# Keys and values of three layers by seven products instead of eight, joined by VectorE

## The chip, the cores and the metric
One core of a Trainium2 chip. The metric is device time in microseconds of one execution of the whole program, median over runs; the profile comes from one further execution, and its times are microseconds from the first instruction.

## What is computed
A decoder of four layers over x (128 x 256), float32. Three of its layers attend to one long context of 12544 rows of 256 (`ctx_1024`). The part that this document is about:

```python
# layer 1 and 3: 16 heads of 16; layer 2: 16 heads of 64
k1 = ctx @ L1_Wk.T + L1_bk;   v1 = ctx @ L1_Wv.T
k3 = (ctx @ L3_Wk.T + L3_bk); v3 = ctx @ L3_Wv.T     # keys then masked
v2 = (ctx @ L2_Wv).reshape(12544, 16, 64)
s0 = (layernorm(x) @ L0_Wq) @ L0_Wk.T @ ctx.T / 16   # scores of layer 0
```
The rest (attention over these keys, experts, a state space layer) follows the preparation and isn't touched.

## The kernel before, in words
`prepare_context` walks the context in GRP=14 groups of GC=7 chunks of P=128 rows (GW=896 columns when turned, HB=448 a half). Groups 0 to 2 (LATE=3) are short: they make only KEPT=3 of the 7 wide value chunks of layer 2; the others are made in a later stage (`l1_state_space`). Groups 3 to 13 are long, 3 to 12 in a hardware loop.

Each engine has its own program, and semaphores order them. In a group:
- TensorE works through `plan`, steps in turn in two pairs of PSUM banks (`work`): scores `s0`; key tiles `k1` 0 and 1, `k3` 0 and 1 (weights stationary, 448 context columns moving); narrow values `v1`, `v3` in fours and threes of chunks (context stationary, 256 weight columns); wide values `v2`, one chunk a step (512 weight columns, twice). The inner dimension is 256, so each result is two matmuls (KT=2); the profile shows a float32 matmul as two records. Ahead of the last step `turn_group` transposes the next group's context into the banks `turn`.
- VectorE takes scores (maximum, then a copy), keys (bias, and mask for `k3`) into `kf`, and every other `v2` chunk; ScalarE takes the narrow values and the other `v2` chunks. Both copy `turn` to `ctxT`, two pieces each.
- A key tile is split into three bfloat16 parts: ScalarE makes the high part (L845), GpSimd subtracts (L870), ScalarE makes the middle (L847), GpSimd the low part (L872). `kf` and `kparts` have two buffers.
- SP issues all DMAs in the order of its program, each behind a `hold`: load of the next group's context and mask, store of `ctxT`, of the fill row, of the parts of four key tiles, of narrow values (`vst`), of `v2` chunks 0 to 2 or 3 (`v2st`), of the rest. One buffer each for `ctxT`, `vst`, `v2st`.
- `STEPS_AT` places 12 small state steps (ScalarE exp L403, VectorE L413) in each long group.

## Time and profile before
| | |
|---|---|
| time, median of 3 runs | 2906.66 us (2901.69 to 2910.8) |
| profiled execution | 2907.48 us, span 2905.8 us |
| TensorE busy | 2746.8 us, 95% |
| VectorE, ScalarE, GpSimd busy | 1634.0, 1484.1, 650.5 us |
| last copy of the preparation | starts at 732.05 us |
| TensorE's mean granted clock | 0.966 |

The preparation is the first quarter of the span. Busy shares of one group of it, and the times from one instruction to the next, say more than these sums.

### The profile page before, as it was taken

The page shows a single profiled execution, that of the slowest core. Times are in us where ns is not written, and L with a number is a line of the kernel's source. Part 1 is how long each engine was busy: PE and PEld are TensorE (multiplying, and loading weights), DVE is VectorE, ACT ScalarE, POOL GpSimd, SP SyncE. Part 2 cuts the span into 40 slices and gives each one's busy share as a digit, 9 for nine tenths or more (in the row PEclk, how much of TensorE's full clock was granted, in tenths as well). Part 3 has the DMA queues.
Part 4 walks back from the last instruction along what each step waited for, and adds up shares of the span by engine and source line. Part 5 has one row for each costly group of instructions (what it writes and reads, how often), then busy time and mean ns, then how long its engine had stood idle before and what let it go on. Part 6 is the DMA issues. An engine that isn't in the chain of part 4 may idle for free. (4 is left out here: it accounts for less than half of the span.)

```text
span 2905.8 us, 66686 instructions
## 1 busy us (share of the span) xinstructions
PE 2746.8 (95%) x24069; PEld 1870.5 (64%) x24069; DVE 1634.0 (56%) x3578; ACT 1484.1 (51%) x2400; POOL 650.5 (22%) x390
## 2 busy tenths in 40 slices
PE   8999999999898899999989999999999799999889
PEld 5555555555768466666556666666666685666688
DVE  3233323323153777887737676767777518888532
ACT  2333333333341588888336666666666334666521
POOL 3332232232000000000005656656565000000000
PEclk9999999999999799999999999999999898999989
DMA  7888888888835999997631222222222384566455
GB/s 246 278 271 263 249 271 257 249 271 241 263 100 180 419 407 393 398 392 285 228 127 59 71 71 71 65 71 71 66 70 89 116 246 121 152 166 158 135 192 180
DMA packets 331565, 578.28 MB, mean 199 GB/s; under 512 B 79792, under 2 KB 265976, under 8 KB 325752
## 3 DMA queue, kind: packets, MB, share of 16 engines
q1 hardware_dynamic: 331408, 576.06, 59.9%
q8 instruction: 114, 1.87, 0.3%
q14 instruction: 43, 0.35, 0.0%
HBM read 394.96 MB, written 181.04 MB: 198 GB/s over the span
## 5 line engine op out<-in xcount | busy, mean ns | idle before, releaser
L1845 POOL TENSOR_TENSOR l2x_sums<-l2x_sums,all_S 128x768 f32<-128x768 f32 (+1 forms) x195 | 405.9, 2082 | 202.7 <-ACT all_S L2167 194.4
L2034 DVE TENSOR_TENSOR l2x_tops<-l2x_scores,l2x_tops 128x768 f32<-128x768 f32 (+1 forms) x208 | 224.8, 1081 | 193.4 <-PE l2x_scores L1908 181.9
L1892 PE MATMUL l2x_key_bank<-ahead_ctx,early_nat_out 128*64 128x512 f32 (+1 forms) x1488 | 318.1, 548 | 0.0
L702 PE MATMUL prep_work<-prep_wv,prep_ctxT 128*128 128x512 f32 x688 | 302.4, 594 | 0.4
L1466 ACT ACTIVATE l3x_pT<-l3x_turned 128x896 f32<-128x896 f32 x224 | 197.7, 916 | 148.2 <-PE l3x_turned L1316 143.2
L1215 ACT ACTIVATE all_S<-all_S,l1x_negmax 128x896 f32<-128x896 f32 x224 | 233.2, 1043 | 44.4 <-DVE l1x_negmax L1151 26.1
L2053 DVE TENSOR_TENSOR all_S<-all_S,l2x_minus 128x1024 f32<-128x1024 f32 x224 | 233.3, 1080 | 17.1 <-PE l2x_minus L1941 17.1
L1058 PE MATMUL l1x_turned<-all_ident,all_S 128*128 128x128 f32 x1568 | 220.3, 281 | 11.8 <-ACT all_S L1215 10.4
L702 PEld LDWEIGHTS prep_work<-prep_wv,prep_ctxT 128*128 128x128 f32 x688 | 128.8, 190 | 156.4 <-issue 145.6
L2167 ACT ACTIVATE all_S<-all_S 128x1024 f32<-128x1024 f32 x224 | 211.4, 957 | 34.3 <-DVE all_S L2053 34.3
L1923 PEld LDWEIGHTS l2x_out<-all_S,l2x_values 128*64 128x64 f32 x3136 | 183.4, 140 | 68.5 <-issue 68.3
L2162 ACT COPY all_S<-l2x_scores 128x1024 f32<-128x1024 f32 x224 | 200.0, 904 | 36.1 <-PE l2x_out L1923 35.5
L1058 PEld LDWEIGHTS l1x_turned<-all_ident,all_S 128*128 128x128 f32 x1568 | 174.1, 144 | 51.5 <-issue 39.1
L1923 PE MATMUL l2x_out<-all_S,l2x_values 128*64 128x128 f32 x3136 | 196.7, 278 | 7.6 <-ACT all_S L2167 7.6
L870 POOL TENSOR_TENSOR prep_kf<-prep_kf,prep_kparts 128x896 f32<-128x896 f32 x56 | 105.5, 1884 | 436.1 <-ACT prep_kparts L845 436.1
L1138 DVE CUSTOM_DVE_ANT_0 all_S<-l1x_scores,l1x_bias 128x448 f32<-128x448 f32 x304 | 181.8, 620 | 24.9 <-PE l1x_scores L1047 21.1
L1391 DVE TENSOR_REDUCE l3x_rowmax<-l3x_scores 128x1 f32<-128x448 f32 x304 | 180.0, 617 | 22.8 <-PE l3x_scores L1308 21.7
L708 PE MATMUL prep_work<-prep_T_v,prep_ctxT 128*128 128x256 f32 x784 | 181.8, 383 | 6.8 <-ACT prep_st_v L748 6.7
L744 DVE COPY prep_st_v<-prep_work 128x1024 f32<-128x1024 f32 x50 | 61.2, 1225 | 221.6 <-PE prep_work L702 221.6
L708 PEld LDWEIGHTS prep_work<-prep_T_v,prep_ctxT 128*128 128x128 f32 x784 | 146.2, 190 | 54.5 <-ACT prep_st_v L748 31.5
L695 PE MATMUL prep_work<-prep_ctxT,prep_T_k 128*128 128x448 f32 x448 | 177.5, 539 | 0.0
L1908 PE MATMUL l2x_scores<-l2x_q_cur,l2x_keys 64*128 64x128 f32 x2240 | 158.6, 283 | 3.0 <-ACT all_S L2162 3.0
(692 smaller groups left out, 4539.2 us busy)
## 6 DMA issues: line engine op xcount, KB each, us to landing
l1x_bias<-in_fside_Bx16xSxS_dram SPq DMA_DIRECT2D x112, 896.0 KB, 7.3
scratch_k<-prep_kparts SPq DMA_DIRECT2D x84, 672.0 KB, 3.3
l1x_k_half<-scratch_k SPq DMA_DIRECT2D x32, 1568.0 KB, 9.9
l2x_values<-scratch_v SPq DMA_DIRECT2D x112, 256.0 KB, 2.7
scratch_k<-prep_kparts SPq DMA_DIRECT2D x56, 448.0 KB, 5.1
scratch_v<-prep_st_v SPq DMA_DIRECT2D x11, 2048.0 KB, 9.3
scratch_v<-prep_st_v SPq DMA_DIRECT2D x14, 1536.0 KB, 7.2
l2x_values<-scratch_v SPq DMA_DIRECT2D x112, 192.0 KB, 2.5
```

What stands on the lines that cost most here:

```text
L702: last = nc.tensor.matmul(w[:, h, :], ctxT[:, k, j * P:(j + 1) * P], wv2[:, k, h * 512:(h + 1) * 512], start=(k == 0), stop=(k == KT - 1))
L708: last = nc.tensor.matmul(w[:, (c - j) // 2, (c - j) % 2 * D:(c - j) % 2 * D + D], ctxT[:, k, c * P:(c + 1) * P], wT[what][:, k, :], start ...
L1058: last = nc.tensor.transpose(turned_ps[c % 2][:, i * P:(i + 1) * P], com.S[:, (c * GC + i) * P:(c * GC + i + 1) * P], com.ident[:, :])
L1215: nc.scalar.activation(s, s, ACT.Exp, bias=negmax[:, 0:1], scale=1.0, accum_out=rowsum[:, c:c + 1]).then_inc(exp_done, 1)
L1466: nc.scalar.activation(pT[c % ring][:, :], turned_ps[c % 2][:, 0:GW], ACT.Exp).then_inc(exp_done, 1)
L1845: nc.gpsimd.tensor_tensor(sums[odd][:, 0:n], sums[odd][:, 0:n], in_memory(u), ALU.add).then_inc(added, 1)
L1892: last = nc.tensor.matmul(key_bank(h == 0, u)[half * VW:(half + 1) * VW, 0:n], wk_cur[h % 2][:, k, :], ahead.piece[u // 2][:, k, c:c + n], ...
L1923: last = nc.tensor.matmul(out_ps[row:row + VW, :], values[m % SLOTS][:, i, :], com.S[:, k * P:(k + 1) * P], start=(k < 2), stop=(k >= CH - 2))
L2034: nc.vector.tensor_tensor(by_halves(tops[:, :], u), by_halves(scores_ps[u % 2][:, :], u), by_halves(tops[:, :], u), ALU.max).then_inc(maxe ...
L2053: nc.vector.tensor_tensor(part, part, minus_ps.unsqueeze(1).to_broadcast([P, blocks_of(u), P]), ALU.add).then_inc(shifted, 1)
L2162: nc.scalar.copy(in_memory(u).rearrange("p (a n) -> p a n", a=2), by_halves(scores_ps[u % 2][:, :], u)).then_inc(stored, 1)
L2167: nc.scalar.activation(in_memory(u), in_memory(u), ACT.Exp).then_inc(exp_done, 1)
```

## The change
Every pair of a 2 x 2 block product is made by Strassen's scheme in Winograd's form: 7 products and 15 sums for 8 products and 4. A pair is the two halves of the 896 columns (keys) or two neighbouring chunks (values: 1+2, 3+4, 5+6; chunk 0 is left over and made as before). `v1` and `v3` are the two column blocks of one pair.

- A group is now: wide values of chunk 0, scores, narrow values of chunk 0, then units: `k1`, narrow (pairs 0 and 1), narrow (pair 2), `k3`, `wide` 0, and in long groups `wide` 1 and 2. A unit is seven products, in the order P1 P5 P6 P7 P2 P3 P4, each into one of four banks, whose roles turn from unit to unit.
- ScalarE copies P1 to SBUF (`first_sum`). VectorE joins in seven additions: BOTH, OTHER, THIRD, CORNER (a result), FIRST, RIGHT, LEFT (results). CORNER frees the next unit's first bank.
- GpSimd makes four sums of the halves of `ctxT` and four of its chunks in every group, and once those of the wide weights; VectorE makes once those of the other weights.
- Scores: VectorE takes the maximum, ScalarE then the copy. In the last group they come at the very end, since part of `S` holds sums until then.
- ScalarE takes chunk 0's values, high parts of `k1` in the first narrow unit, of `k3` in `wide` 0, middle parts of `k3` in unit 5 or the last; GpSimd does two first subtractions, then two last. The mask stays in bytes and is multiplied into both `k3` tiles after the unit. On SP the narrow store and the mask's load come before the parts of `k3`. `powers` has 6 buffers for 12.

Added lines that matter (what they replace is in the functions above; `lhs` and `rhs` of a product are slices or sums):
```diff
+        self.powers = [ph.sb(f"powers{i}", [P, P]) for i in range(self.n // 2)]
...
+        short = [("k1", 0), ("narrow", 0), ("narrow", 1), ("k3", 0), ("wide", 0)]
+        plan = short + [("wide", 1), ("wide", 2)]
+        WIDE = ((0, KEPT), (KEPT, GC))
+        PLAIN, STEPS = 3, 7
+        STEPS_AT = {("wide", 0): range(0, 6), ("wide", 1): range(6, 12)}
         LAST_STEPS = states.total - (GRP - 1 - LATE) * states.n
...
+                    store_parts(g, 0)
+                    n = units.index(("narrow", 1))
+                    hold(sp, held, plain_taken, g * PLAIN + narrow_at(g))
+                    hold(sp, held, combined, done(g, n, LEFT))
                     for n in ("v1", "v3"):
                         sp.dma_start(scr.v[n][:, :, bass.ds(g * GC, GC), :].rearrange("h p c e -> p h c e"),
                                      vst[n][:, :, :, :]).then_inc(narrow_stored, 16)
+                    if not is_last(g):
+                        hold(sp, held, masked, g * KT + KT)
+                        load_mask(g + 1)
+                    store_parts(g, 1)
+                    for i, (c0, c1) in enumerate(WIDE[0:1] if len(units) == len(short) else WIDE):
+                        n = units.index(("wide", 2 * i))
+                        hold(sp, held, combined, done(g, n, LEFT))
                         sp.dma_start(scr.v["v2"][:, :, bass.ds(g * GC + c0, c1 - c0), :].rearrange("h p c e -> p h c e"),
                                      v2st[:, :, c0:c1, :]).then_inc(wide_stored[i], 16)
...
+                    pe.wait_ge(turn_copied["v"], g * 2 + 4)
+                    if not started:
+                        pe.wait_ge(wide_loaded, 16)
+                    else:
+                        pe.wait_ge(combined, done(g, 0, 0) - 2)
+                    for h in range(2):
+                        for k in range(KT):
+                            last = nc.tensor.matmul(work[:, A + h, :], ctxT[:, k, 0:P], wv2[:, k, h * 512:(h + 1) * 512],
+                                                    start=(k == 0), stop=(k == KT - 1))
+                    last.then_inc(work_full, 1)
+                    def query_scores():
+                        for h in range(2):
+                            for k in range(KT):
+                                last = nc.tensor.matmul(work[:, B + h, 0:HB], qfT[:, k, :],
+                                                        ctxT[:, k, h * HB:(h + 1) * HB],
+                                                        start=(k == 0), stop=(k == KT - 1))
+                        last.then_inc(work_full, 1)
+                    pe.wait_ge(turn_copied["s"], g * 2 + 4)
+                    if started:
+                        pe.wait_ge(combined, done(g, 0, 0))
+                    if not is_last(g):
+                        query_scores()
+                    pe.wait_ge(plain_taken, g * PLAIN + 1)
+                    for m, v in enumerate(("v1", "v3")):
+                        for k in range(KT):
+                            last = nc.tensor.matmul(work[:, DD, m * D:(m + 1) * D], ctxT[:, k, 0:P], wT[v][:, k, :],
+                                                    start=(k == 0), stop=(k == KT - 1))
+                    last.then_inc(work_full, 1)
+                    for i, unit in enumerate(units):
+                        n = n0 + i
+                        if unit == ("k1", 0):
+                            pe.wait_ge(keys_summed, g + 1)
+                            if not started:
+                                pe.wait_ge(weights_summed, 3)
+                                pe.wait_ge(wide_summed, 1)
+                        if unit == ("narrow", 0):
+                            pe.wait_ge(chunks_summed, g + 1)
+                        one, five, six, seven = roles(i, units)
+                        if i:
+                            pe.wait_ge(combined, done(g, i - 1, CORNER))
+                        elif not is_last(g):
+                            pe.wait_ge(plain_taken, g * PLAIN + 2)
+                        product(unit, one, "11", "11")
+                        if i:
+                            pe.wait_ge(combined, done(g, i - 1, FIRST))
+                        else:
+                            pe.wait_ge(plain_taken, g * PLAIN + narrow_at(g))
+                        product(unit, five, 0, 0)
+                        if i:
+                            pe.wait_ge(combined, done(g, i - 1, RIGHT))
+                        product(unit, six, 1, 1)
+                        if i:
+                            pe.wait_ge(combined, done(g, i - 1, LEFT))
+                        product(unit, seven, 2, 2)
+                        if i == len(units) - 1 and not is_last(g):
                             turn_group(g + 1)
+                        pe.wait_ge(first_copied, n + 1)
+                        product(unit, one, "12", "21")
+                        pe.wait_ge(combined, done(g, i, BOTH))
+                        product(unit, six, 3, "22")
+                        pe.wait_ge(combined, done(g, i, OTHER))
+                        product(unit, five, "22", 3)
+                    if is_last(g):
+                        pe.wait_ge(combined, done(g, len(units) - 1, LEFT))
+                        query_scores()
...
+                    def take_top():
+                        dve.wait_ge(work_full, scored(g, units))
+                        nc.vector.tensor_reduce(com.mx0[:, bass.ds(g, 1)], work[:, B:B + 2, 0:HB],
+                                                mybir.AxisListType.XY, ALU.max).then_inc(top_taken, 1)
+                    if not is_last(g):
+                        take_top()
+                    for i, unit in enumerate(units):
+                        last_unit = i == len(units) - 1 and not is_last(g)
+                        n = columns(unit)
+                        first, both, other = (shaped(unit, t[:, 0:n]) for t in (first_sum, both_sum, other_sum))
+                        one, five, six, seven = roles(i, units)
+                        def add_to(out, b, sum_so_far, row=None):
+                            product = shaped(unit, work[:, b, 0:n])
+                            if unit[0][0] == "k" and row is not None:
+                                nc.vector.scalar_tensor_tensor(out=out, in0=product, scalar=bk[unit[0]][:, row:row + 1],
+                                                               in1=sum_so_far, op0=ALU.add, op1=ALU.add
+                                                               ).then_inc(combined, 1)
+                            else:
+                                nc.vector.tensor_tensor(out, product, sum_so_far, ALU.add).then_inc(combined, 1)
+                        dve.wait_ge(first_copied, n0 + i + 1)
+                        dve.wait_ge(work_full, full(g, i, P6))
+                        if i or not (isinstance(g, int) and g == 0):
+                            dve.wait_ge(combined, done(g, i - 1, LEFT) if i else done(g, 0, 0))
+                        add_to(both, six, first)
+                        dve.wait_ge(combined, done(g, i, BOTH))
+                        add_to(other, five, both)
+                        dve.wait_ge(work_full, full(g, i, P7))
+                        dve.wait_ge(combined, done(g, i, OTHER))
+                        add_to(both, seven, both)
+                        wait_for_room(dve, g, unit)
+                        add_to(place(unit, 1, 1), seven, other, 1)
+                        if last_unit:
+                            t0, t1, _, _ = turned_last(units)
+                            take_turned(dve, nc.vector.tensor_copy, g + 1, t0, full(g, i - 1, P4))
+                            take_turned(dve, nc.vector.tensor_copy, g + 1, t1, full(g, i, P2))
+                        dve.wait_ge(work_full, full(g, i, P2))
+                        add_to(place(unit, 0, 0), one, first, 0)
+                        dve.wait_ge(work_full, full(g, i, P3))
+                        add_to(place(unit, 0, 1), six, other, 0)
+                        dve.wait_ge(work_full, full(g, i, P4))
+                        dve.wait_ge(combined, done(g, i, THIRD))
+                        add_to(place(unit, 1, 0), five, both, 1)
+                        if unit[0] == "k3":
+                            for t, step in enumerate((RIGHT, LEFT)):
+                                dve.wait_ge(combined, done(g, i, step))
+                                nc.vector.tensor_tensor(kf[t][:, :], kf[t][:, :], mask[:, :], ALU.mult).then_inc(masked, 1)
+                        if isinstance(g, int) and g == LATE - 1 and unit == ("narrow", 1):
                             states.vector_front(dve)
+                        for step in steps_at(g, unit):
+                            states.vector_step(dve, g - LATE, step)
+                    if is_last(g):
+                        take_top()
...
+                    act.wait_ge(wide_stored[0], g * 16 + 16)
+                    act.wait_ge(work_full, filled(g) + 1)
+                    nc.scalar.copy(v2st[:, :, 0, :], work[:, A:A + 2, :].rearrange("p b (h e) -> p (b h) e", e=64)
+                                   ).then_inc(plain_taken, 1)
+                    if not is_last(g):
+                        take_scores()
+                    act.wait_ge(narrow_stored, g * 32 + 32)
+                    act.wait_ge(work_full, filled(g) + narrow_at(g))
+                    for m, n in enumerate(("v1", "v3")):
+                        last = nc.scalar.copy(vst[n][:, :, 0, 0:16],
+                                              work[:, DD, m * D:(m + 1) * D].rearrange("p (h e) -> p h e", e=16))
+                    last.then_inc(plain_taken, 1)
+                    for i, unit in enumerate(units):
+                        n = columns(unit)
+                        last_unit = i == len(units) - 1 and not is_last(g)
+                        act.wait_ge(work_full, full(g, i, P1))
+                        if i:
+                            act.wait_ge(combined, done(g, i - 1, FIRST))
+                        elif not (isinstance(g, int) and g == 0):
+                            act.wait_ge(combined, done(g, 0, 0) - 2)
+                        nc.scalar.copy(first_sum[:, 0:n], work[:, roles(i, units)[0], 0:n]).then_inc(first_copied, 1)
+                        if unit == ("narrow", 0):
+                            take_high(0)
+                            take_high(1)
+                        if last_unit:
+                            take_turned(act, nc.scalar.copy, g + 1, turned_last(units)[2], full(g, i - 1, P4))
+                        if last_unit:
+                            take_turned(act, nc.scalar.copy, g + 1, turned_last(units)[3], full(g, i, P4))
+                        if unit[0] == "narrow":
+                            take_middle(unit[1])
+                        if unit == ("narrow", 1) and isinstance(g, int) and g == LATE - 1:
+                            states.scalar_front(act)
+                        if unit == ("wide", 0):
+                            take_high(2)
+                            take_high(3)
+                            if not isinstance(g, int):
                                 act.wait_ge(states.rate_ready, KT)
                                 act.wait_ge(states.steps_step, 3)
+                        for step in steps_at(g, unit):
+                            states.scalar_step(act, g - LATE, step)
+                        if unit == units[min(5, len(units) - 1)]:
+                            take_middle(2)
+                            take_middle(3)
...
+                    take_rest(0)
+                    take_rest(1)
+                    take_low(0)
+                    take_low(1)
+                    take_rest(2)
+                    take_rest(3)
+                    take_low(2)
+                    take_low(3)
```

## Rows read from the trace of the kernel before
**Rows 1.** Windows view: us, busy us by engine, clock, DMA share, GB/s.
```profile
199.00:253.00 54.00, 53.63 (x168) 30.28 (x167) 17.42 (x26) 18.85 (x39) 15.07 (x8) 1.00 0.85 260
```
**Rows 2.** TensorE's timeline, long group: start, us, instructions and their number.
```profile
199.11 3.17 PE L695 MATMUL prep_work<-prep_ctxT,prep_T_k 128*128 128x448 f32 x8
202.12 3.62 PE L708 MATMUL prep_work<-prep_T_v,prep_ctxT 128*128 128x256 f32 x16
205.57 3.17 PE L695 MATMUL prep_work<-prep_ctxT,prep_T_k 128*128 128x448 f32 x8
...
223.95 21.08 PE L702 MATMUL prep_work<-prep_wv,prep_ctxT 128*128 128x512 f32 x48
244.86 1.69 PE L661 MATMUL prep_turn<-all_ident,prep_ctx_nat 128*128 128x128 f32 x14
246.39 3.60 PE L702 MATMUL prep_work<-prep_wv,prep_ctxT 128*128 128x512 f32 x8
249.83 3.17 PE L695 MATMUL prep_work<-prep_ctxT,prep_qfT 128*128 128x448 f32 x8
252.83 3.17 PE L695 MATMUL prep_work<-prep_ctxT,prep_T_k 128*128 128x448 f32 x8
```
**Rows 3.** TensorE's timeline, the start of the preparation.
```profile
19.96 3.17 PE L695 MATMUL prep_work<-prep_ctxT,prep_T_k 128*128 128x448 f32 x8
...
144.21 2.04 PE L695 MATMUL prep_work<-prep_ctxT,prep_T_k 128*128 128x448 f32 x5
```
**Rows 4.** VectorE's timeline, the end of the preparation.
```profile
732.05 1.23 DVE L744 COPY prep_st_v<-prep_work 128x1024 f32<-128x1024 f32 x1 [5.12 <-PE prep_work L702]
```
**Rows 5.** Groups by line and shape, whole span: VectorE; busy us, mean ns.
```profile
L2053 DVE TENSOR_TENSOR all_S<-all_S,l2x_minus 128x768 f32<-128x768 f32 x112 | 106.1, 948 | 0.0
...
L2513 DVE TENSOR_TENSOR l0f_h<-l0f_lin,l0f_h_act 128x512 f32<-128x512 f32 x9 | 6.2, 691 | 30.5 <-ACT l0f_h_act L2479 30.5
...
L3172 DVE TENSOR_TENSOR all_x<-l1a_y,all_x 128x256 f32<-128x256 f32 x1 | 0.4, 425 | 2.5 <-PE l1a_y L3128 2.5
```
**Rows 6.** VectorE's timeline, the head of a long group.
```profile
251.17 0.62 DVE L780 CAST prep_mask<-prep_mask_u 128x896 f32<-128x896 uint8 x1
251.82 0.68 DVE L783 TENSOR_SCALAR prep_fill_tile<-prep_mask,prep_fill_value 3x896 bf16<-3x896 f32 x1
253.14 1.09 DVE L799 TENSOR_REDUCE all_mx<-prep_work 128x896 f32 x1 [0.64 <-PE prep_work L695]
254.14 1.08 DVE L800 COPY all_S<-prep_work 128x896 f32 x1
```
**Rows 7.** Groups by line and shape, 0 to 760 us: the other engines.
```profile
L870 POOL TENSOR_TENSOR prep_kf<-prep_kf,prep_kparts 128x896 f32<-128x896 f32 x56 | 105.5, 1884 | 436.1 <-ACT prep_kparts L845 436.1
...
L845 ACT CAST prep_kparts<-prep_kf 128x896 bf16<-128x896 f32 x56 | 52.5, 938 | 162.5 <-DVE prep_kf L809 119.7 <-DMA scratch_k<-prep_kparts 23.3 <-DVE prep_kf L811 19.4
...
L413 DVE SCALAR_TENSOR_TENSOR all_k_rev<-prep_powers,prep_weight,all_k_rev 128x128 f32<-128x128 f32 x128 | 36.4, 347 | 0.0
L744 ACT COPY prep_st_v<-prep_work 128x1024 f32<-128x1024 f32 x36 | 36.4, 1012 | 146.3 <-PE prep_work L702 146.3
...
L727 ACT COPY prep_ctxT<-prep_turn 128x512 f32<-128x512 f32 x14 | 8.2, 585 | 23.3 <-PE prep_work L702 11.9 <-PE prep_turn L661 11.3
```
**Rows 8.** Windows view: key parts being stored, then mostly narrow values.
```profile
318.00:323.00 5.00, 4.68 (x17) 2.66 (x16) 0.95 (x1) 2.19 (x5) 3.44 (x2) 1.00 1.00 367
341.00:350.00 9.00, 9.00 (x22) 3.99 (x21) 3.82 (x8) 3.36 (x10) 0.00 (x0) 1.00 1.12 233
```
**Rows 9.** TensorE's timeline after the preparation: two idle spells.
```profile
735.77 5.33 PE L1058 MATMUL l0x_turned<-all_ident,all_S 128*128 128x128 f32 x28 [3.83 <-ACT all_S L1215]
743.37 4.97 PE L1080 MATMUL l0x_out<-l0x_v_half,l0x_pT 128*128 128x256 f32 x14 [2.27 <-DMA l0x_v_half<-in_ctx_dram]
...
748.94 3.19 PE L1080 MATMUL l0x_out<-l0x_v_half,l0x_pT 128*128 128x256 f32 x14
```
**Rows 10.** Windows view: the clock in the first of them.
```profile
738.00:740.00 2.00, 1.85 (x9) 1.48 (x8) 1.09 (x1) 2.00 (x4) 0.00 (x0) 0.50 0.93 201
```

More of the change, by code:

```diff
@@ L508, in steps_at, with roles @@
+        PLAIN, STEPS = 3, 7
+        STEPS_AT = {("wide", 0): range(0, 6), ("wide", 1): range(6, 12)}
+        LAST_STEPS = states.total - (GRP - 1 - LATE) * states.n
+        assert KEPT == 3 and 0 < LAST_STEPS <= states.n
+        P1, P5, P6, P7, P2, P3, P4 = range(1, 8)
+        BOTH, OTHER, THIRD, CORNER, FIRST, RIGHT, LEFT = range(1, 8)
+        def roles(i, units):
+            return ROLES[(i - (len(units) - 1)) % 3]
+        def steps_at(g, unit):
             if isinstance(g, int) and g < LATE:
@@ L524, in each_group, with done @@
+        def done(g, n, step):
+            return (units_before(g) + n) * 7 + step
         def each_group(engine, one):
```

405 lines of the change are left out of this document (213 added, 192 removed).

## The prediction
> **What bounds the kernel now.** I read the row of windows first. In a steady group of the preparation TensorE is busy 53.63 of 54 us at granted clock 1.00; VectorE works 17.4, ScalarE 18.9, GpSimd 15.1 us, and the DMA engines are at 0.85 [rows 1]. So TensorE sets the pace, and DMA is the next bound. The timeline of TensorE gives the price of each block, start to start: a key tile 3.01 (four matmuls of 448 columns, 0.75 each), 16 records of 256 columns 3.45 (0.43 a matmul), a wide chunk 3.44 (0.86 a matmul), the turning of the next group 1.53; `k1` to the next `k1` is 199.11 to 252.83, 53.7 us [rows 2]. The same view of the start has the first `k1` at 19.96 and that of group 3 at 144.21: the three short groups take 41.4 us each [rows 3]. VectorE's last copy ends at 733.3 [rows 4].
>
> **What goes from TensorE.** A unit has 7 products in place of 8: key tiles 14x0.375=5.26 for 6.0, first narrow unit 7x0.86=6.03 for 6.9, the second 3.02 for 3.45, each wide unit 6.03 for 6.9. The odd chunk costs what it did (3.44 and 1.72), scores 3.0, turning 1.5. A long group sums to 3.44+3.0+1.72+5.26+6.03+3.02+5.26+18.1+1.53=47.4, a short one to 35.3. If TensorE stayed full, that would give 11x6.3+3x6.1, some 85 us less a longer start. What takes it back are orders, so I walk a group through.
>
> **Prices of the new work.** VectorE joins with 7 additions a unit, PSUM plus SBUF: 0.69 at 512 columns, 0.43 at 256 [rows 5], 0.62 at 448 between them, 0.05 more with a bias. VectorE starts 0.31 after TensorE's block is over (252.83 to 253.14); an instruction that waits for the one before starts 0.03 after its end, one that doesn't starts 0.08 before it [rows 6]. ScalarE's copy of one bank is 0.59, its conversion of 896 columns 0.94, GpSimd's subtraction 1.88 [rows 7]. GpSimd's 4 sums of 448 and 4 of 384 columns are not shown; by 2.1 ns a column 0.94 each, at most 1.88 each.
>
> **Inside the units.** Product 6 ends 3x0.86=2.58 into a wide unit, then 0.31, four additions (BOTH, OTHER, THIRD, CORNER) 2.74, and 0.1 for the handover to TensorE, which no row of mine shows alone (0.03 within an engine, 0.31 the other way): the next unit's first product may start at 5.7, TensorE gets there at 6.03. Keys: 5.2 against 5.26. So a wide or key unit hides its additions, the key unit barely. Only the 256-column unit is late, 3.4 for 3.0. The two mask products after `k3` (896 columns, 1.08 each by the slope of [rows 5]) hold BOTH of the next unit to 23.6, and cost 0.5; the six state steps behind `wide` 0 and 1 (0.27 each, 0.35 less the 0.08) cost 0.2.
>
> **The long group**, in us from its first `k1` product; each time is the later of what the instruction needs, plus the prices above. `k1`: product 6 ends at 2.25, BOTH starts 2.55, OTHER 3.2, THIRD 3.85, CORNER ends 5.1, FIRST 5.7, RIGHT 6.3, LEFT 6.9. ScalarE converts the two high parts 6.9 to 8.7; GpSimd has both first subtractions before both last ones, so 7.9 to 11.7, then 11.7 to 13.6 and 13.6 to 15.5. First narrow unit 5.3 to 11.3, second to 14.5 (it waits 0.06 for CORNER and a little in its middle), `k3` from 14.6, joined 21.5, masked 22.6 and 23.6. `wide` 0 from 19.9: BOTH 23.6 for 22.7, P4 ends 26.0, LEFT 28.1, steps to 29.8. `wide` 1 from 26.4: BOTH 29.7, LEFT 34.3, steps to 36.0. `wide` 2 from 32.6: BOTH 36.0, CORNER 38.7, two turned copies, FIRST 40.5, LEFT 41.7, while TensorE does P7, the turning, P2, P3 and P4 to 40.4. Next group: odd wide chunk 40.6 to 44.0 (needs FIRST), scores to 47.0, narrow chunk to 48.7. The maximum comes now before the copy and on another engine: 47.3 to 48.4, ScalarE's copy to 49.3, then `k1`: 49.4. GpSimd's key sums start at 41.1 when the last turned copy is in; 4x0.94 gives 45, twice that 48.7: hidden either way, and the chunk sums behind them are wanted only 5.3 later.
>
> But the odd chunk is copied at the head of the group into `v2st`, which must have been stored, and that store stands on SP behind the `k3` parts, whose middle parts ScalarE makes only in `wide` 1. On SP's queue the narrow store and the mask load have been moved ahead of the `k3` parts. DMA: `k1` parts, 3.67 MB at the 367 GB/s of such a burst, 14.8 to 24.7; narrow values 9 us (233 GB/s) to 33.7 [rows 8]; `k3` parts ready at 33.3 and 35.2, sent to 41.9; wide store (1.57 MB) to 46.3, landed 46.9. ScalarE wanted it at 44.3. Its copy ends 47.9, narrow chunk 49.7, `k1` at 49.8, and 0.3 before P5: 50.1. I add 0.3 for small waits the walk leaves out: L=50.4 (48 if all but TensorE's sum is hidden, 53 if DMA is a tenth slower), against 53.7. Behind ScalarE's wait for the store stand the copy of the scores and of the narrow chunk; TensorE waits for both, VectorE for TensorE, GpSimd has its sums done.
>
> The Trainium skill, "SBUF — State Buffer", section "Who interferes with whom", says that a VectorE instruction with two SBUF inputs and a GpSimd instruction that reads SBUF block each other for a whole instruction. Here that touches the mask products and the state steps; no row of mine shows such a pair side by side. In the walk only the second six steps (34.3 to 36.0) meet GpSimd (33.3 to 35.2), by 0.9; by that rule L would be up to 51.3, without it 50.4.
>
> **The short group.** `wide` 0 is here the last unit, and ScalarE's program has both turned copies ahead of the high parts of `k3`, the second of them behind P4. `wide` 0 starts at 19.9, P4 ends 27.7; turned copy 28.0 to 28.6; high parts to 30.3; GpSimd 29.6 to 33.3; middle parts to 34.3; low parts 33.3 to 35.2 and to 37.1. TensorE meanwhile has finished the odd wide chunk (31.6) and scores (34.6), and waits: the narrow chunk needs the bank that ScalarE empties, ScalarE waits for the wide store, SP holds that behind the second `k3` part. Parts 36.4 to 43.8, wide store to 48.2, landed 48.8. Copy 49.8, narrow 51.6, `k1` at 51.7, 0.3 for P5: 52.0. TensorE has then stood 15 us. After the 3.83 us that it stands at the end of the preparation its clock is granted at 0.50, and after 2.27 us 14 records take 4.97 instead of 3.19 [rows 9, 10]: 1.8 us more here. With the table load and state front once, S=54.0 (51 if the clock stays and DMA is quicker, 57 if slow), against 41.4. The wait that takes the place of the hidden store comes three times.
>
> **Start and end.** Group 0: odd chunk 16.9 to 20.3, scores 23.3, maximum 24.7, copy 25.6, `k1` at 25.7 for 19.96; GpSimd's sums of weights and keys lie under that. Last group: no turning, P4 at 38.6, LEFT 40.1, scores now at the very end: 43.1, maximum 44.5, copy 45.5. DMA's rest and the first load of the next stage shift alike. Twelve `powers` fewer, the `mask` left in bytes (one 0.62 conversion a group less on an engine with time) and the moved mask load cost nothing: VectorE idles there.
>
> **Sum**: 25.7+3x54.0+10x50.4+45.5=737.2, against 733.3: 3.9 us more. The profiled execution is 2907.48 (span 2905.8), 0.8 over the median of the runs, 2906.66. Forecast 2911.
>
> **Rivals.**
> 1. The early groups' stall is short and the long groups run nearly at TensorE's pace: S=51, L=48.5: 25.7+153+485+45.5=709.2, 24 less, 2883. For it: TensorE's sum of 47.4, and GpSimd, ScalarE and VectorE all have room. Against: the store's landing is after the wish by 2.6 us in the walk. With S at 54 it decides from L=49.1 down.
> 2. The ring through DMA binds the long groups: `k1` parts, narrow values, `k3` parts, wide store, odd chunk, `k1` again. With L=52.5 and S=55: 25.7+165+525+45.5=761, 28 more, 2935. For it: DMA already at 0.85 of the time, and the narrow stretch runs only at 233 GB/s. With S at 54 it decides from L=50.9 up.
> 3. The change does only what its count says and TensorE stays full: 25.7+106+474+45.5=651, 82 less, 2825. Against: the order of the stores in the short groups.
> 4. VectorE is the bound: with additions of 0.85 in place of 0.69 the corner comes at 6.4 in place of 5.7 and each wide unit loses 0.35, keys 0.5: L=52.5 again, 2932. Against: [rows 5] shows sizes at a constant slope.
>
> **How the numbers follow.** Forecast 0.36 (its own range 2900 to 2920), rival 1 0.24, rival 2 0.25, rival 3 0.05, rival 4 0.10. A measurement of this kernel can tell about 0.3%, 8.7 us. Faster: rivals 1 and 3, 0.29; slower: 2 and 4, 0.35; the same 0.36. The range takes in rivals 1, 2 and 4 with what bounds S and L: 2880 to 2942.
>
> **What would show it.** TensorE idle some 15 us three times before the narrow products of groups 1, 2 and 3, released by ScalarE's `v2st` copy, that one by DMA of scratch_v; clock below 1 behind each. `k1` to `k1` 52 to 56 us in short groups, 50 to 51 in long ones. PE busy down by about 85 us in the preparation; VectorE's additions 0.62 to 0.69. I am wrong if the wide store lands before ScalarE asks in short groups, or if long groups are over 51.5 or under 49.

## The result, and the profile after

The changed kernel takes 2927.98 us (median of 5 runs, 2920.8 to 2932.45), the kernel before 2906.66 (5 runs, 2900.37 to 2910.8): a ratio of 1.0077, interval 1.0057 to 1.0097. It is slower by 21 us, where 4 were forecast. That lies outside the range that the forecast gave itself (2900 to 2920) and inside the wide one that takes in the rivals (2880 to 2942). The profiled execution has a span of 2923.4 us.

First the windows view of the changed kernel: three us at the end of the first stall, a short group, a long group and the whole preparation. The columns are as in [rows 1]: the stretch, its length, busy us of TensorE, its weight loads, VectorE, ScalarE and GpSimd, the clock, the DMA share, GB/s.

```profile
88.00:91.00 3.00, 2.20 (x5) 1.84 (x6) 0.00 (x0) 1.56 (x2) 0.00 (x0) 0.50 1.01 370
...
92.37:148.10 55.73, 39.36 (x124) 23.09 (x122) 25.78 (x41) 13.05 (x19) 23.46 (x16) 0.84 0.71 212
...
254.54:305.19 50.65, 49.00 (x151) 26.49 (x150) 37.52 (x67) 17.86 (x33) 23.69 (x16) 1.00 0.90 275
...
16.00:758.00 742.00, 660.48 (x2012) 361.69 (x2009) 501.32 (x873) 235.86 (x418) 336.50 (x228) 0.96 0.83 251
```

A long group is 50.65 us here for 53.7 in [rows 1, 2], and TensorE is busy for 49.0 of it. A short group is 55.73 for 41.4 in [rows 3], and TensorE is idle for 16.4 of it. VectorE's work in a long group went from 17.4 to 37.5 us, GpSimd's from 15.1 to 23.7.

TensorE's timeline of the changed kernel: start, us, engine, line, operation, tiles, shape and number; in brackets the idle time just before and what ended it. L758 is the odd wide chunk, L765 the scores, L779 the narrow chunk, L716 the key products (the two bare `prep_ctxT,prep_T_k` ones open `k1`), L707 the turning.

```profile
22.66 5.58 PE L758 MATMUL prep_work<-prep_wv,prep_ctxT 128*128 128x512 f32 x8 [5.67 <-DVE prep_ctxT L830]
28.07 3.17 PE L765 MATMUL prep_work<-prep_ctxT,prep_qfT 128*128 128x448 f32 x8
31.08 1.89 PE L779 MATMUL prep_work<-prep_T_v,prep_ctxT 128*128 128x256 f32 x8
35.94 1.07 PE L716 MATMUL prep_work<-prep_ctxT,prep_T_k 128*128 128x448 f32 x2 [2.97 <-ACT all_S L1010]
...
92.37 1.70 PE L716 MATMUL prep_work<-prep_ctxT,prep_T_k 128*128 128x448 f32 x2
...
122.05 3.67 PE L758 MATMUL prep_work<-prep_wv,prep_ctxT 128*128 128x512 f32 x8 [0.57 <-DVE prep_st_v L934]
125.56 3.17 PE L765 MATMUL prep_work<-prep_ctxT,prep_qfT 128*128 128x448 f32 x8
144.52 3.78 PE L779 MATMUL prep_work<-prep_T_v,prep_ctxT 128*128 128x256 f32 x8 [15.79 <-ACT prep_st_v L1015]
148.10 1.54 PE L716 MATMUL prep_work<-prep_ctxT,prep_T_k 128*128 128x448 f32 x2
...
254.54 0.92 PE L716 MATMUL prep_work<-prep_ctxT,prep_T_k 128*128 128x448 f32 x2
...
260.06 1.03 PE L736 MATMUL prep_work<-prep_T_v,prep_ctxT 128*128 128x256 f32 x4
...
290.81 1.69 PE L707 MATMUL prep_turn<-all_ident,prep_ctx_nat 128*128 128x128 f32 x14
...
295.81 3.70 PE L758 MATMUL prep_work<-prep_wv,prep_ctxT 128*128 128x512 f32 x8 [0.74 <-DVE prep_st_v L934]
299.35 3.17 PE L765 MATMUL prep_work<-prep_ctxT,prep_qfT 128*128 128x448 f32 x8
303.36 1.99 PE L779 MATMUL prep_work<-prep_T_v,prep_ctxT 128*128 128x256 f32 x8 [0.84 <-ACT prep_st_v L1015]
305.19 0.92 PE L716 MATMUL prep_work<-prep_ctxT,prep_T_k 128*128 128x448 f32 x2
...
701.15 3.67 PE L758 MATMUL prep_work<-prep_wv,prep_ctxT 128*128 128x512 f32 x8 [0.82 <-DVE prep_st_v L934]
708.48 3.11 PE L779 MATMUL prep_work<-prep_T_v,prep_ctxT 128*128 128x256 f32 x8 [3.66 <-ACT prep_st_v L1015]
```

The first `k1` comes at 35.94 for 19.96 in [rows 3]. The next ones are at 92.37, 148.10 and 203.62, so the three short groups take 56.4, 55.7 and 55.5 us; the stall before the narrow chunk is 15.99, 15.79 and 16.07. From 203.62 to the `k1` at 711.38 the ten long groups take 50.8 each on average: 50.9 the first, 50.65 the next eight, and 51.6 the one that ends with the head of the last group, where no scores stand between the odd chunk and the narrow one and TensorE waits 3.66 for the store. After a stall the eight narrow products stand at 3.78 (the clock is 0.50 in the window of 88 to 91), in a long group at 1.99.

Who holds whom is read from ScalarE's timeline between groups 1 and 2, and from SP's beside it (DMAs issued; start, us from first to last issue):

```profile
122.07 1.78 ACT L1001 CAST prep_kparts<-prep_kf 128x896 bf16<-128x896 f32 x2
125.01 0.94 ACT L1005 CAST prep_kparts<-prep_kf 128x896 bf16<-128x896 f32 x1 [1.16 <-POOL prep_kf L1102]
126.86 0.94 ACT L1005 CAST prep_kparts<-prep_kf 128x896 bf16<-128x896 f32 x1 [0.91 <-POOL prep_kf L1102]
143.46 1.01 ACT L1015 COPY prep_st_v<-prep_work 128x1024 f32<-128x1024 f32 x1 [15.67 <-DMA scratch_v<-prep_st_v]
```

```profile
128.75 5.41 SPq L617 DMA_DIRECT2D scratch_k<-prep_kparts  x6
134.28 1.19 SPq L644 DMA_DIRECT2D scratch_v<-prep_st_v  x1
135.59 3.09 SPq L603 DMA_DIRECT2D prep_ctx_nat<-in_ctx_dram  x1
```

ScalarE has the odd chunk in its banks at 125.6 and may not copy it: `v2st` still holds the values that SP stores only at 134.28, behind the `k3` parts (128.75). The store's end lets the copy start at 143.46, 9.2 us after its issue, and the context load of the next group, issued at 135.59, runs beside it. The view of waits over 16 to 760 us gives the total (engine, line, what it waited for; us, times, longest):

```profile
ACT prep_st_v L1015 <- DMA scratch_v<-prep_st_v: 115.6, 13, 15.9
...
PE prep_work L779 <- ACT prep_st_v L1015: 59.3, 13, 16.1
```

The start and the end of the preparation on VectorE. First its first turned copy before the change, then the changed kernel (its end compares with [rows 4], where the last copy began at 732.05):

```profile
15.72 1.51 DVE L727 COPY prep_ctxT<-prep_turn 128x512 f32<-128x512 f32 x2 [2.13 <-issue]
```

```profile
21.31 1.29 DVE L830 COPY prep_ctxT<-prep_turn 128x512 f32<-128x512 f32 x2 [6.12 <-DMA prep_bk<-in_L_xattn_bk_dram]
22.52 0.85 DVE L976 TENSOR_TENSOR all_xn<-prep_T_k 128x128 f32<-128x128 f32 x1
...
24.65 1.24 DVE L981 TENSOR_TENSOR all_S<-prep_T_k,all_xn 128x128 f32<-128x128 f32 x1
...
32.80 0.41 DVE L854 TENSOR_TENSOR prep_wq<-prep_T_v,prep_nat_v 128x256 f32<-128x256 f32 x1
...
33.73 1.07 DVE L916 TENSOR_REDUCE all_mx<-prep_work 128x1 f32<-128x896 f32 x1
...
758.29 0.17 DVE L1394 TENSOR_REDUCE l0x_negmax<-all_mx 128x1 f32<-128x14 f32 x1 [1.30 <-PEq L578]
```

That last instruction, the first of the next stage, stood at 734.19 before. So the preparation is 24.1 us longer. Behind it both kernels run the same code. In the ten profiled executions of this study (both kernels and the eight experiments) the span from that instruction to the end is 2159 to 2172 us; the kernel before is at the upper edge with 2171.6, the changed one at 2165.1. That part scatters by itself, and the preparation's 24.1 lies within the interval of the ratio (0.57% to 0.97% are 17 to 28 us). Below I give the time of this mark beside each ratio, since it sees the preparation alone.

Prices of the new work, by line and shape, 16 to 760 us (busy us, mean ns; they answer to [rows 5, 7]):

```profile
L1102 POOL TENSOR_TENSOR prep_kf<-prep_kf,prep_kparts 128x896 f32<-128x896 f32 x56 | 105.2, 1891 | 296.1 <-ACT prep_kparts L1001 296.1
...
L413 DVE SCALAR_TENSOR_TENSOR all_k_rev<-prep_powers,prep_weight,all_k_rev 128x128 f32<-128x128 f32 x128 | 44.1, 406 | 0.0
...
L934 DVE TENSOR_TENSOR prep_T_k<-prep_work,prep_T_k 128x512 f32<-128x512 f32 x50 | 34.6, 692 | 2.4
...
L849 POOL TENSOR_TENSOR prep_key_sums<-prep_ctxT 128x448 f32<-128x448 f32 x14 | 17.4, 1240 | 59.5 <-ACT prep_ctxT L830 59.5
```

The last thing to read is VectorE in a long group, the one that begins with `k1` at 659.80, at the two rounds of six state steps (L413) and at FIRST of the last unit:

```profile
688.07 1.75 DVE L413 SCALAR_TENSOR_TENSOR all_k_rev<-prep_powers,prep_weight,all_k_rev 128x128 f32<-128x128 f32 x6
...
694.18 2.38 DVE L413 SCALAR_TENSOR_TENSOR all_k_rev<-prep_powers,prep_weight,all_k_rev 128x128 f32<-128x128 f32 x6
...
700.32 0.68 DVE L934 TENSOR_TENSOR prep_st_v<-prep_work,all_S 128x512 f32<-128x512 f32 x1
```

Between the mask products (681.62) and this addition VectorE has no gap. GpSimd makes its last two low parts from 691.35 to 695.08: the first six steps run without it, the second six beside it and take 0.6 longer. The addition ends at 701.0 and releases the odd chunk at 701.15, before which TensorE was idle for 0.82.

### The profile page after: what moved, and what is told of

Read it like the earlier page. It is cut to its first block and busy times, and to the rows that moved or that the text cites. A ratio compares the mean times of both kernels' runs of the same rounds, so it can differ in the third digit from the quotient of the medians.

```text
span 2923.4 us, 67966 instructions
## 1 busy us (share of the span) xinstructions
PE 2691.7 (92%) x23857; PEld 1820.6 (62%) x23857; DVE 1909.2 (65%) x4128; ACT 1473.0 (50%) x2316; POOL 776.0 (27%) x506
## 5 line engine op out<-in xcount | busy, mean ns | idle before, releaser
L2412 ACT ACTIVATE all_S<-all_S 128x1024 f32<-128x1024 f32 x224 | 211.3, 956 | 34.4 <-DVE all_S L2298 34.4
L934 DVE TENSOR_TENSOR prep_T_k<-prep_work,all_S 128x512 f32<-128x512 f32 (+2 forms) x92 | 57.8, 628 | 158.5 <-PE prep_work L716 95.7
L2153 PEld LDWEIGHTS l2x_scores<-l2x_q_cur,l2x_keys 64*128 64x128 f32 x2240 | 139.5, 188 | 33.7 <-issue 31.6
L1371 ACT COPY l1x_pT<-l1x_turned 128x896 f32<-128x896 f32 x154 | 138.0, 896 | 44.5 <-PE l1x_turned L1303 44.5
L1033 ACT COPY all_S<-prep_work 128x512 f32<-128x512 f32 (+2 forms) x92 | 49.1, 534 | 216.8 <-PE prep_work L736 138.5
L2137 PEld LDWEIGHTS l2x_key_bank<-ahead_ctx,early_nat_out 128*64 128x64 f32 x1488 | 94.6, 136 | 99.1 <-issue 87.1
```

Of the source, the lines that this page charges most:

```text
L2137: last = nc.tensor.matmul(key_bank(h == 0, u)[half * VW:(half + 1) * VW, 0:n], wk_cur[h % 2][:, k, :], ahead.piece[u // 2][:, k, c:c + n], ...
L2153: last = nc.tensor.matmul(scores_ps[u % 2][:, c:c + P], keys[key_buffer(h % 2, u)][rows, i * P:(i + 1) * P], q_cur[h % 2][rows, :], start= ...
L2412: nc.scalar.activation(in_memory(u), in_memory(u), ACT.Exp).then_inc(exp_done, 1)
```

## The experiments

All eight start from the changed kernel. They ran on two other chips, where the kernel before had medians of 2899.79 and 2899.64; so ratios to the kernel before are compared, 1.0077 being that of the changed kernel.

**Experiment 1: the store of chunks 0 to 2 ahead of the `k3` parts on SP.** The parts of `k3` are issued behind the first wide store.

```
-                    store_parts(g, 1)
                     for i, (c0, c1) in enumerate(WIDE[0:1] if len(units) == len(short) else WIDE):
+                        if i:
+                            store_parts(g, 1)
...
+                    if len(units) == len(short):
+                        store_parts(g, 1)
```

> The store of wide values (chunks 0 to 2) goes to SP's queue ahead of the parts of k3, in short and long groups. Theory (TensorE's 16 us stalls in groups 1 to 3 come from ScalarE waiting for that store, which stands behind k3's parts): the store no longer waits for GpSimd's last low part nor for 2.75 MB; short groups fall from 55.9 to 47 to 49 us, long ones from 50.8 to about 50, the program from 2928 to about 2896 (2886 to 2904), under the kernel before. Rival (DMA as a whole is the bound, order does not matter): the parts come later instead, short groups stay over 54, the program within 5 us of 2928.

Measured: 2882.08 us, ratio 0.9944, interval 0.9923 to 0.9964; the mark at 716.56, 41.7 earlier than in the changed kernel. TensorE's timeline of this kernel:

```profile
77.07 3.78 PE L782 MATMUL prep_work<-prep_T_v,prep_ctxT 128*128 128x256 f32 x8 [5.32 <-ACT prep_st_v L1018]
80.65 1.70 PE L719 MATMUL prep_work<-prep_ctxT,prep_T_k 128*128 128x448 f32 x2
```

The stall fell from 16 to 5.3 us, the short groups from 56 to 44.2, 45.05 and 44.8 (47 to 49 were expected), the steady long ones from 50.65 to 50.13, where TensorE no longer waits for the store. One moved DMA turns the loss of 0.8% into a gain of 0.6%. The store is now issued 29.8 us after `k1` (66.24 less 36.49) in place of 41.9 (134.28 less 92.37), 12 us earlier, and the stall is shorter by nearly as much. Of the 41.7 us 33.7 are in the three short groups and 8.3 in the ten long ones; the start is 0.6 later.

**Experiment 2: VectorE's wait for the biases moved to their first use.**

```
-                dve.wait_ge(bias_loaded, 16 * 2 * (P // HEADS))
...
+                        if isinstance(g, int) and g == 0 and i == 0:
+                            dve.wait_ge(bias_loaded, 16 * 2 * (P // HEADS))
                         add_to(place(unit, 1, 1), seven, other, 1)
```

> VectorE waits for the key biases only before the first key addition of group 0, not ahead of its first copies of the turned context. Theory (of the 10 us that the start was longer than forecast, the greater part is this wait, and the clock that falls behind it): VectorE's first turned copy at 15.7 instead of 21.3, the first k1 product at 28 to 31 instead of 35.9, the program 5 to 8 us faster, about 2921. Rival (the start is set by VectorE's and GpSimd's sums, whatever the copies do): the first k1 product stays at 34 to 36 and the program at 2928.

Measured: 2919.35 us, ratio 1.0082, interval 1.0062 to 1.0101; the mark at 754.69, 3.6 earlier. VectorE's timeline of this kernel, at its weight sums:

```profile
15.46 1.51 DVE L830 COPY prep_ctxT<-prep_turn 128x512 f32<-128x512 f32 x2 [0.80 <-issue]
...
17.82 0.28 DVE L977 TENSOR_TENSOR prep_q0T<-prep_T_k 128x128 f32<-128x128 f32 x1
18.14 1.24 DVE L979 TENSOR_TENSOR prep_q0T<-prep_q0T,prep_T_k 128x128 f32<-128x128 f32 x1
```

The first copy is back at 15.46 (before: 15.72), `k1` comes at 29.86, 6.1 earlier, and the lead is still 5.6 at the first steady long group (248.97 for 254.54). Of it 3.6 is left at the mark, where 5 to 8 were expected: 2.1 are lost ahead of the last group's narrow chunk, where TensorE waits 5.15 for the store instead of 3.66. 3.6 us are 0.12%, less than the interval, so the ratio can't show it. That the bias wait made the start late is shown; that it matters to the whole is not.

**Experiment 3: GpSimd's sums wait for VectorE's weight sums.**

```
                 pool.wait_ge(wT_in_psum, 5)
+                pool.wait_ge(weights_summed, 3)
```

> GpSimd starts its sums only when VectorE has made all its sums of the weights, so the two never work side by side at the start. Theory (VectorE's sums with both operands in SBUF and GpSimd's sums block each other for whole instructions): VectorE's twelve sums, 22.5 to 33.2 us beside GpSimd, take 3.5 to 4.5 us in all, each of 128 columns 0.28 to 0.30 instead of up to 1.24, GpSimd's of 448 columns 1.13 or less instead of 1.2 to 1.3. Rival (the sums are long by themselves, waits from step to step): they still take over 8 us. The whole time is not the question: 2925 to 2935.

One run: 2926.58 us, the mark at 757.03, 1.3 earlier. VectorE's timeline of this kernel:

```profile
20.49 1.29 DVE L830 COPY prep_ctxT<-prep_turn 128x512 f32<-128x512 f32 x2 [6.27 <-DMA prep_bk<-in_L_xattn_bk_dram]
21.70 0.28 DVE L976 TENSOR_TENSOR all_xn<-prep_T_k 128x128 f32<-128x128 f32 x1
...
24.69 0.42 DVE L854 TENSOR_TENSOR prep_wq<-prep_T_v,prep_nat_v 128x256 f32<-128x256 f32 x1
```

The same twelve sums take 3.4 us alone (21.70 to 25.11) and 10.7 beside GpSimd (22.52 to 33.21 in the changed kernel). `k1` comes at 35.14 all the same: now GpSimd's key sums end last (3.49 us of idle time before it are released by them), since the added wait puts all of GpSimd's sums 7 us later. So the contention is real, but what it costs the start isn't priced by this run: removing it and delaying GpSimd nearly cancel.

**Experiment 4: TensorE kept busy in the stalls of groups 1 and 2.** 240 bf16 products into a bank that is free are put ahead of the wait for the narrow chunk; what the kernel computes stays the same.

```
+                    if isinstance(g, int) and 0 < g < LATE:
+                        keep_busy(nc, com, turn[:, 0, :], 240)
                     pe.wait_ge(plain_taken, g * PLAIN + 1)
```

> While TensorE waits for the odd chunk's bank in groups 1 and 2 it runs 240 small bfloat16 products of the unit matrix into a bank that is free (nothing of the result changes). Theory (3 us of each short group are the clock that falls in the wait): clock 1.00 throughout, narrow chunk 1.9 instead of 3.8 us, short groups of about 53 in place of 55.9 where the wait was filled. Rival (the clock costs nothing because the chain through DMA sets the end of the group anyway): the groups stay at 55 to 56 us.

One run: 2928.89 us, the mark at 756.14, 2.1 earlier. TensorE's timeline of this kernel at both narrow chunks:

```profile
87.12 1.99 PE L781 MATMUL prep_work<-prep_T_v,prep_ctxT 128*128 128x256 f32 x8 [2.83 <-ACT prep_st_v L1017]
...
141.03 3.49 PE L781 MATMUL prep_work<-prep_T_v,prep_ctxT 128*128 128x256 f32 x8 [3.19 <-ACT prep_st_v L1017]
```

In the first the clock stayed at 1.00 and the narrow chunk cost 1.99; in the second the clock was 0.66 from 140 to 145 and it cost 3.49, nearly the untreated 3.78 of group 3. The short groups were 53.3, 55.4 and 55.3 for 56.4, 55.7 and 55.5. The two idle spells differ by 0.36 us only, so this run doesn't tell what decides. Where the clock held, the narrow chunk and the five units to the next odd chunk (88.95 to 117.77, 28.8 for 29.7) gave back 2.6 us together. The result is mixed, and a better answer is to remove the stall.

**Experiment 5: the odd chunk gets a buffer and a store of its own**, issued ahead of the `k1` parts; the wide store begins at chunk 1.

```
+        v2odd = ph.sb("st_v2odd", [P, HEADS, 1, 64])
...
-                    act.wait_ge(wide_stored[0], g * 16 + 16)
+                    act.wait_ge(stores.odd, g * 16 + 16)
...
-                    nc.scalar.copy(v2st[:, :, 0, :], work[:, A:A + 2, :].rearrange("p b (h e) -> p (b h) e", e=64)
+                    nc.scalar.copy(v2odd[:, :, 0, :], work[:, A:A + 2, :].rearrange("p b (h e) -> p (b h) e", e=64)
```

> The odd chunk's wide values have a buffer and a store of their own, issued ahead of the parts of k1; the order of all else is the changed kernel's. Theory (the stall is ScalarE's wait for the one wide buffer): no wait for a store is left; the next end in a short group is GpSimd, whose key sums follow its last low part of k3: short groups 43 to 44.5 us instead of 55.9, long ones 49.9 to 50.2, ratio to the kernel before 0.990 to 0.994. Rival (DMA in all sets the short groups, 11.8 MB each): they stay at 46 or more, ratio 0.998 or more.

Measured: 2886.07 us (four runs, 2874.82 to 2886.99), ratio 0.9956, interval 0.9941 to 0.9971; the mark at 713.95, 44.3 earlier. TensorE's timeline of this kernel:

```profile
77.41 1.86 PE L723 MATMUL prep_work<-prep_ctxT,prep_T_k 128*128 128x448 f32 x2 [4.71 <-POOL prep_key_sums L861]
```

The wait for the store is gone though the wide store stays where it was on SP, and the next one shows: TensorE stands 4.7 us before `k1` for GpSimd's key sums, which stand behind the subtractions of `k3` in GpSimd's program. Short groups 42.0, 44.1, 44.5 (43 to 44.5 were expected); long ones 50.1, as expected. The ratio is not: 0.990 to 0.994 was expected. The profiled execution is the fastest of the four, 11 us under the median, so the mark and the median don't tell the same here; against the changed kernel's 1.0077 the gain is clear by either. The reuse of the buffer was the cause of the stall, whichever side it is undone from.

**Experiment 6: in short groups ScalarE makes the high parts of `k3` ahead of its turned copies.**

```
+                        if unit == ("wide", 0) and last_unit:
+                            take_high(2)
+                            take_high(3)
                         if last_unit:
                             take_turned(act, nc.scalar.copy, g + 1, turned_last(units)[2], full(g, i - 1, P4))
```

> Only ScalarE's order in a short group's last unit is changed: the high parts of k3 before the two turned copies, not behind them and behind P4. Theory (the chain to the stall is high part, GpSimd, middle part, GpSimd, store): the last low part 3 to 4 us earlier, the stall of TensorE 12 to 13 us instead of 16, short groups 52 to 53.5 us instead of 55.9; long groups the same. Rival (the chain is DMA's, whose queue is only just free then): stall and groups change by less than 1 us.

One run: 2918.57 us, the mark at 744.80, 13.5 earlier. The stalls are 12.34, 12.31 and 12.58, the short groups 51.2, 51.9 and 51.9, so some 4 us less each, a little more than expected (52 to 53.5); the long ones 50.7 as they were. The chain is as described: high parts, subtraction, middle parts, low parts, `k3` stores, wide store, copy, with the turned copies ahead of it before this edit.

**Experiment 7: experiment 1, and ScalarE copies the scores first;** VectorE takes the maximum from the copy in SBUF.

```
-                        dve.wait_ge(work_full, scored(g, units))
-                        nc.vector.tensor_reduce(com.mx0[:, bass.ds(g, 1)], work[:, B:B + 2, 0:HB],
-                                                mybir.AxisListType.XY, ALU.max).then_inc(top_taken, 1)
+                        dve.wait_ge(plain_taken, g * PLAIN + (PLAIN if is_last(g) else 2))
+                        nc.vector.tensor_reduce(com.mx0[:, bass.ds(g, 1)], com.S[:, bass.ds(g * GW, GW)],
+                                                mybir.AxisListType.X, ALU.max).then_inc(top_taken, 1)
...
-                        act.wait_ge(top_taken, g + 1)
```

> On top of the store ahead of k3's parts: ScalarE copies the scores first, and VectorE takes the maximum from the copy, so TensorE's first key product no longer waits for both in turn. Theory (the walk: k1 0.7 later than the narrow chunk's end, then 0.3 for its copy): long groups 49.3 to 49.6 us instead of 50.13, ratio 0.991 to 0.993 against 0.9944. Rival (that time is hidden behind GpSimd's key sums): long groups stay within 0.2 of 50.13.

Measured: 2879.06 us, ratio 0.9931, interval 0.9915 to 0.9948; the mark at 709.05. Against experiment 1 that is 7.5 us in the preparation, and 0.13% in the ratio, with intervals that overlap. The long groups went from 50.13 to 49.48: the 0.6 us that TensorE stood before `k1` for the copy behind the maximum is gone. That is 5.0 of the 7.5. Another 3.1 are at the start (first `k1` at 33.39 for 36.49), where the maximum stood behind VectorE's weight sums; the short groups take 0.7 more together.

**Experiment 8: experiments 1, 2, 5, 6 and 7 together.** No edit is new.

> Own buffer and store for the odd chunk, the wide store ahead of k3's parts, ScalarE's high parts first in the short groups, the copy before the maximum, and the wait for the key biases where they are used. Theory: the terms add: short groups 39.5 to 42 us, long ones 49.2 to 49.6, first k1 product at 29 to 30, ratio to the kernel before 0.982 to 0.987. Rival (with these waits gone DMA or GpSimd binds all groups): long groups stay at 50, short ones at 44, ratio 0.989 or more.

Measured: 2851.96 us, ratio 0.9841, interval 0.9828 to 0.9854; the mark at 684.78, 73.5 earlier than in the changed kernel and 49.4 earlier than before the change. TensorE's timeline and one window of this kernel:

```profile
28.46 1.08 PE L726 MATMUL prep_work<-prep_ctxT,prep_T_k 128*128 128x448 f32 x2 [2.40 <-POOL prep_key_sums L864]
...
68.39 1.02 PE L726 MATMUL prep_work<-prep_ctxT,prep_T_k 128*128 128x448 f32 x2 [1.35 <-POOL prep_key_sums L864]
```

```profile
194.29:243.79 49.50, 48.74 (x152) 26.62 (x151) 37.47 (x68) 17.82 (x33) 23.72 (x17) 1.00 0.92 282
```

The short groups are 39.9, 38.0 and 38.6, below the 41.4 of [rows 3] for the first time (and two of them below the 39.5 to 42 expected), the long ones 49.5. It beats both kernels: the count of products was worth its work once these waits were gone. In the long groups TensorE still stands 0.69 before each odd chunk for VectorE's FIRST.

## Why the prediction was right and where it was not

**The mechanism was right.** The forecast named ScalarE's wait for the wide store, with SP holding that store behind the `k3` parts, three times some 15 us before the narrow chunks of groups 1, 2 and 3. The trace has 15.99, 15.79 and 16.07, with that releaser. Experiment 1 (order on SP), 5 (buffer) and 6 (what the parts wait for) each touch one link of it, and the short groups fall by 11, 12 and 4 us. VectorE's additions are at 0.69 for 512 columns and 0.62 for 448, as priced. That it decides the sign is shown by experiment 1, which turns the loss into a gain. The forecast's own sign is worth less: its +4 us were under half of the 8.7 that it said a measurement can tell, and it gave "the same" 0.36 and "slower" 0.35; the measured +21 is clear of that.

**The size was off by 20 us**, 24.1 for 3.9 in the preparation, and nearly all misses went the same way. By the terms of the sum:

- *Start, 25.7 forecast, 35.94 measured: 10.2 of the 20.* The walk of group 0 took the odd chunk as ready at 16.9, as the turned copies stood before. It missed that the wait for the biases had been moved ahead of VectorE's first turned copies: they start at 21.31 instead of 15.72, released by the DMA of `prep_bk`. The odd chunk starts at 22.66, 5.8 late, and costs 5.41 for 3.44 after the idle spell: 2.0. The last 2.2 are the maximum, at 33.73 in place of 31.5, behind VectorE's weight sums; experiment 7, which takes the copy ahead of the maximum, gets 3.1 back there. The forecast put these sums at nothing. It named the rule of the Trainium skill, "SBUF — State Buffer", section "Who interferes with whom", and applied it to mask products and state steps alone. The trace agrees with that rule, for the sums too: a sum of 128 columns costs 0.28 while GpSimd waits (experiment 3) and up to 1.24 beside it, about as long as one of GpSimd's own sums of 512 columns there, 1.26.
- *Short groups, 54.0 each forecast, 56.4, 55.7 and 55.5 measured: 5.7.* Two terms were too small. The wide store took 9.2 us to its end, the context load beside it; that is some 1.3 late in each against the walk's 48.8 after `k1`. And the lower clock cost more than the 1.8 taken for one row of 14 records: the narrow chunk 1.8 (3.58 for 1.8), and `k1` behind it another 1.1 in group 1 and 0.6 in group 2; group 0 paid 1.6 for the idle time before its `k1`. Against that stand the small margins of the walk, which weren't needed.
- *Long groups, 50.4 forecast, 50.8 measured: 3.8.* Nearly right. The eight steady ones are at 50.65, 2.1 of the 3.8; the first adds 0.5, and the last 1.2, for its 3.66 us of idle time and a narrow chunk at a lower clock (3.11). Two waits that the walk had named are confirmed by experiments: the store cost 0.5 (50.65 against 50.13 in experiments 1 and 5; the walk's own times differ by 0.4, `k1` at 49.8 for 49.4), and the copy behind the maximum 0.65 (50.13 against 49.48 in experiment 7; the walk had 0.7). What it left out of the 50.4 is the contention of the second six state steps with GpSimd. The walk put them from 34.3 to 36.0 after `k1`, with 0.9 beside GpSimd; they run from 34.4 to 36.8, 0.6 longer than the first six. VectorE has no gap from the mask products on, so the last unit's FIRST ends late by it, and the odd chunk starts at 41.35 instead of 40.6, after 0.82 of idle time. The path is read from the timeline; no run moved the steps. Smaller delays at the other units came to 0.1 to 0.3 against the bare products, and the walk had most of them.
- *Last group, 45.5 forecast, 46.0 measured: 0.5.*

**TensorE's busy time** was to fall by about 85 us in the preparation; it fell from 706.0 to 660.5, by 45.5. From `k1` to `k1` a long group's fell from 53.35 to 49.0, by 4.35 for 6.3 (the delays inside units stand in the records as busy time), a short one's from 39.9 to 39.4, by 0.5 for 6.1 (which counted 1.5 us of idle time before the change as busy), at a mean clock of 0.84. Ten long and three short groups make some 36 of the missing 40; the rest was not traced.

**The rivals.** Rival 1 (S=51, L=48.5) needed a short stall; the stall is there, and L wasn't to be had even without it. Rival 2 (DMA as the ring that binds, L=52.5, S=55) gave a time near the measured one, 2935, from another place: its long groups are not there, and at a DMA share of 0.92 experiment 8 has them at 49.5. Its number was nearer than the forecast's 2911, and that is luck. Rival 3 fell with the stall, and in the long groups with the waits above. Rival 4 falls with the price of the additions, though VectorE is what the odd chunk waits for in every long group. By the rule on contention the prediction gave a long group up to 0.9 more; the six steps that meet GpSimd took 0.6 more. The two mask products took 1.08 each all 28 times, as forecast without contention. (`powers` lost six buffers, not the twelve that the prediction says; nothing in the sum hangs on it.)

**The signs I set.** The three stalls with their releasers, the clock below 1 behind each and the prices of the additions held. The short groups were to be 52 to 56 (one is at 56.4), the long ones 50 to 51 (nine of ten; the last is at 51.6, just over the 51.5 named as a sign of being wrong), and TensorE's busy time was to fall by 85 us (it fell by 45.5). The wide store never landed before ScalarE asked. What none of the signs watched was the start, where half of the miss lies.

## What to carry to other kernels

When a change moves an operation to the head of a loop, look at the buffer it writes: the question is when the last reader of the turn before lets go, and what stands ahead of that reader on its in-order queue. A store that frees the buffer wanted next goes ahead of stores whose buffers are wanted later; that one order was worth 1.3% of the whole time here, and decided whether an eighth fewer products was a gain or a loss. And read each moved wait of the diff against the first instruction behind it: at the start of a stage nothing hides it.

## What the runs showed of the hardware

- Sums of two SBUF tiles on VectorE take up to four times as long beside GpSimd's sums (0.28 to 1.24 us for 128 columns, 0.42 to 1.2 for 256), while additions with one input in PSUM stayed at 0.62 to 0.69. In experiment 2 the step is seen within one timeline: 0.28 or 0.29 for each of the first five sums, the last of which starts with GpSimd's first instruction (17.81), and 1.24 for the next.
- GpSimd's own sums cost more than by the slope of its longer ones: 1.13 for 448 columns without VectorE's sums beside them (experiment 3), in place of 0.94, against 1.89 for 896. In the changed kernel the means by kind are 1.14 to 1.34.
- After idle spells of 16 us TensorE was granted 0.50 (1.2 of 2.4 GHz) in the next products: the narrow chunk took 3.78 for 1.89. The 5.3 us stall of experiment 1 was followed by the same 3.78 at 0.50, so there the short stall cost as much in clock as the long one. Behind the 5.67 before the first odd chunk the mean clock was 0.65 (5.58 for 3.67), behind the 3.66 before the last narrow chunk 0.61 (3.11 for 1.89). The idle spells of 0.7 to 0.9 in the long groups left it at 1.00.
